# Ternary feed-forward network: mean of squares and scaling of the root made by GpSimd instead of VectorE

## The diff under test

GpSimd now makes the mean of squares, waits for it, makes the power -1/2 of it as before, and multiplies that root by two scales of the token, `up_scale` and `up_full`. VectorE no longer makes the mean of squares nor scales `largest`, and its drain between the two is gone; `h_max` and `h_scale` take the scaled roots in place of the root. `h_scale` has one factor fewer. VectorE waits for the two products where it waited for the root.

```diff
+    rms_up, rms_full = sb("rms_up", [P, TILES]), sb("rms_full", [P, TILES])
+    rms_scaled = g.sem("tf_rms_scaled")
...
             nc.gpsimd.tensor_tensor(out=hw[t % 2], in0=h[t % 2], in1=m.ln_weight[:],
                                     op=ALU.mult).then_inc(weighted, 1)
+            at = slice(t, t + 1)
+            pool.wait_ge(squared, t + 1)
+            nc.gpsimd.tensor_scalar(mean_sq[:, at], squares[:, at], inputs.square_scale[:, at], RMS_EPS,
+                                    ALU.mult, ALU.add).then_inc(mean_done, 1)
             pool.wait_ge(mean_done, t + 1)
-            nc.gpsimd.tensor_tensor(out=rms[:, t:t + 1], in0=mean_sq[:, t:t + 1], in1=m.minus_half[:],
+            nc.gpsimd.tensor_tensor(out=rms[:, at], in0=mean_sq[:, at], in1=m.minus_half[:],
                                     op=ALU.pow).then_inc(rms_done, 1)
+            pool.wait_ge(rms_done, t + 1)
+            nc.gpsimd.tensor_tensor(out=rms_up[:, at], in0=rms[:, at], in1=inputs.up_scale[:, at],
+                                    op=ALU.mult).then_inc(rms_scaled, 1)
+            nc.gpsimd.tensor_tensor(out=rms_full[:, at], in0=rms[:, at], in1=inputs.up_full[:, at],
+                                    op=ALU.mult).then_inc(rms_scaled, 1)
...
         nc.vector.tensor_reduce(largest[:, at], hw[t % 2], AX.X, ALU.max, apply_absolute_value=True)
-        dve.wait_ge(squared, t + 1)
-        nc.vector.tensor_scalar(mean_sq[:, at], squares[:, at], inputs.square_scale[:, at], RMS_EPS,
-                                ALU.mult, ALU.add).then_inc(mean_done, 1)
-        dve.drain()
-        nc.vector.tensor_scalar(largest[:, at], largest[:, at], inputs.up_scale[:, at], None, ALU.mult)
 
     def scales(dve, t):
         at = slice(t, t + 1)
-        dve.wait_ge(rms_done, t + 1)
+        dve.wait_ge(rms_scaled, 2 * t + 2)
         dve.drain()
-        nc.vector.tensor_scalar(h_max[:, at], largest[:, at], rms[:, at], QUANT_EPS, ALU.mult, ALU.max)
+        nc.vector.tensor_scalar(h_max[:, at], largest[:, at], rms_up[:, at], QUANT_EPS, ALU.mult, ALU.max)
         dve.drain()
         nc.vector.reciprocal(h_inv[:, at], h_max[:, at])
         dve.drain()
-        nc.vector.tensor_scalar(h_scale[:, at], h_inv[:, at], rms[:, at], inputs.up_full[:, at],
-                                ALU.mult, ALU.mult).then_inc(scaled, 1)
+        nc.vector.tensor_scalar(h_scale[:, at], h_inv[:, at], rms_full[:, at], None,
+                                ALU.mult).then_inc(scaled, 1)
```

## The program it belongs to

```python
def activation_quant(x):                       # 8 bits, one scale per token
    s = 127 / jnp.clip(jnp.max(jnp.abs(x), axis=-1, keepdims=True), 1e-5, None)
    return jnp.clip(jnp.round(x * s), -128, 127) / s

def weight_quant(w):                           # -1, 0 or 1 times one scale
    s = 1.0 / jnp.clip(jnp.mean(jnp.abs(w)), 1e-5, None)
    return jnp.clip(jnp.round(w * s), -1.0, 1.0) / s

def bit_linear(x, w):
    return jnp.einsum('bsh,oh->bso', activation_quant(x), weight_quant(w))

def rms_norm(x, weight, eps=1e-6):
    var = jnp.mean(x * x, axis=-1, keepdims=True)
    return weight * (x * jax.lax.rsqrt(var + eps))

h = jax.nn.silu(bit_linear(x, w_gate)) * bit_linear(x, w_up)   # 256 -> 1024
h = rms_norm(h, ln_weight)
return bit_linear(h, w_down)                                   # 1024 -> 256
```

## Where the time went without the edit

| | |
|---|---|
| median of 3 runs | 736.52 us (736.5 to 737.62) |
| profiled execution | 737.57 us, span 735.1 us |
| VectorE (DVE) busy | 582.3 us, 79% of the span |
| TensorE (PE) busy | 667.5 us, 91% |
| ScalarE (ACT) busy | 421.5 us, 57% |
| GpSimd (POOL) busy | 383.5 us, 52% |
| from 220 to 236 us: PE, DVE, ACT, POOL busy | 12.82, 14.54, 13.60, 9.43 of 16.00 us |

### Its profile

How to read it: one execution, slowest core, us unless ns; L and a number is a source line. 1 busy time by engine, 2 the same in 40 slices (tenths; PEclk the granted TensorE clock), 3 DMA queues, 4 the chain that set the end, 5 groups by cost and what they waited for, 6 DMA issues and landing times. The chain is left out here.

```text
span 735.1 us, 15685 instructions
## 1 busy us (share of the span) xinstructions
PE 667.5 (91%) x5457; PEld 447.1 (61%) x5463; DVE 582.3 (79%) x1151; ACT 421.5 (57%) x1321; POOL 383.5 (52%) x337
## 2 busy tenths in 40 slices
PE   7998899997657799999997999699999999999986
PEld 4675677786325454444435776477767777777743
DVE  4568899776889866576768898988888898889777
ACT  2568778655768412322357885355656565665575
POOL 1502755282346253333696553566666778776411
PEclk9999999999989899999999999999999999999999
DMA  9564000220001024410000000023422121221001
GB/s 225 153 206 190 1 2 2 62 63 1 1 1 51 19 83 111 176 37 2 21 23 1 2 2 1 22 66 102 128 93 65 46 64 49 62 63 27 2 1 58
DMA packets 33589, 41.95 MB, mean 57 GB/s; under 512 B 15088, under 2 KB 23280, under 8 KB 32624
## 3 DMA queue, kind: packets, MB, share of 16 engines
q1 hardware_dynamic: 32288, 39.95, 18.2%
q10 hardware_dynamic: 1232, 1.11, 0.5%
HBM read 40.00 MB, written 1.05 MB: 56 GB/s over the span
## 5 line engine op out<-in xcount | busy, mean ns | idle before, releaser
L2562 POOL TENSOR_TENSOR ra_direct<-ra_direct,ra_crossed 128x512 f32<-128x512 f32 x64 | 81.3, 1271 | 71.2 <-DVE ra_crossed L2740 70.9
L2740 DVE SCALAR_TENSOR_TENSOR ra_crossed<-bank,ra_bias,ra_sin 64x512 f32<-64x512 f32 x128 | 96.0, 750 | 1.9
L1890 POOL TENSOR_TENSOR r_turned<-r_times_a,r_times_b 128x1024 f32<-128x1024 f32 x24 | 56.5, 2352 | 62.6 <-DVE r_times_b L2112 62.6
L853 POOL TENSOR_TENSOR c_probs<-c_probs,c_inverse 128x512 f32<-128x512 f32 x32 | 33.3, 1041 | 56.6 <-DVE c_inverse L880 56.6
L2696 ACT ACTIVATE ra_probs_t<-bank 64x256 f32<-64x256 f32 x64 | 24.2, 378 | 62.7 <-PE bank L2636 62.3
L2704 ACT ACTIVATE ra_probs<-ra_masked,ra_neg_max 128x64 f32<-128x64 f32 x128 | 43.0, 336 | 17.9 <-DVE ra_neg_max L2760 17.6
L2198 POOL TENSOR_TENSOR ra_w_lo<-ra_raw,ra_w_hi 128x768 f16<-128x768 f32 x32 | 52.8, 1649 | 0.0
L817 ACT ACTIVATE c_probs<-bank,c_neg_max 128x128 f32<-128x128 f32 x128 | 45.6, 384 | 11.5 <-DVE c_neg_max L871 11.4
L59 PE MATMUL bank<-xt_hi,ra_w_hi 128*128 128x512 f16 x128 | 49.1, 383 | 0.9 <-PEq L1833 0.9
L59 PE MATMUL bank<-xt_hi,ra_w_lo 128*128 128x512 f16 x128 | 49.0, 382 | 0.0
L59 PE MATMUL bank<-xt_lo,ra_w_hi 128*128 128x512 f16 x128 | 48.8, 381 | 0.0
(11 more groups left out here) (317 smaller groups left out, 2200.1 us busy)
## 6 DMA issues: line engine op xcount, KB each, us to landing
ra_raw<-l_attn_w_dram SPq DMA_DIRECT2D x32, 384.0 KB, 3.0
wq<-l_wq_dram SPq DMA_DIRECT2D x16, 256.0 KB, 3.3
wo<-l_wo_dram SPq DMA_DIRECT2D x16, 256.0 KB, 3.6
wkcq<-l_wkcq_dram SPq DMA_DIRECT2D x16, 192.0 KB, 3.2
ra_wo<-l_attn_wo_dram SPq DMA_DIRECT2D x1, 2048.0 KB, 11.0
wqr<-l_wqr_dram SPq DMA_DIRECT2D x16, 96.0 KB, 2.9
x_res<-x_dram ACTq DMA_DIRECT2D x4, 256.0 KB, 5.3
wkv<-l_wkv_dram SPq DMA_DIRECT2D x16, 64.0 KB, 2.8
```

Source lines behind the costliest of these rows:

```text
L853: nc.gpsimd.tensor_tensor(out=probs[u][:, at, :], in0=probs[u][:, at, :], in1=inverse[u][:, at].unsqueeze(2).broadcast_to([P, HP, L]), op= ...
L1890: nc.gpsimd.tensor_tensor(out=turned[k % 3][:], in0=times_a[k % 2][:], in1=times_b[k % 2][:], op=ALU.add).then_inc(rotated, 1)
L2562: nc.gpsimd.tensor_tensor(out=direct[e][k][:], in0=direct[e][k][:], in1=crossed[k][:], op=ALU.add).then_inc(roped, 1)
L2740: ins = nc.vector.scalar_tensor_tensor(dst[out_lo:out_lo + rows].rearrange("p t (b s) -> p (t b) s", b=2), src[lo:lo + rows], bias[e][lo:l ...
```

## A guess before measuring

VectorE was taken to set the ternary network's pace, about 5.46 us a tile without idle time. Of at most 8 x 0.43 = 3.4 us, 0.38 us a tile, 3.0 us, was counted, nearly all reaching the end: 733.5 us, range 732.4 to 736.2.

## Measured

Change in run time: -0.46%.

| | before | after |
|---|---|---|
| median | 736.52 us (735.0 to 738.11, 5 runs) | 733.45 us (730.26 to 734.99, 5 runs) |
| ratio | | 0.9954, 95% interval 0.9934 to 0.9974 |
| span of the profiled execution | 735.1 us | 730.4 us |
| first reduction to last integers in the ternary network | 47.11 us | 43.31 us |

The kernel is faster by 3.07 us in the medians; the interval allows 1.9 to 4.9 us. The last row of the table is the sharpest measure of the change: it runs from the start of the first reduction (`tf_largest`) to the start of the last instruction that makes integers (`tf_h_int`), and it lost 3.80 us. It is one execution of each kernel, but within each trace the distance between two later reductions repeats to 0.02 us.

A forecast was written before the change was run, and what follows sets the result against it.

The forecast's parts named there:

- 0.43 us a tile: VectorE between reduction and integers: without the two column instructions and drain, integers start 0.43 us earlier, 3.4 us at most.
- The loop through GpSimd: GpSimd's product of h with norm weights waits for VectorE's multiplication after the integers; loop shrinks by the same 0.43 us.
- 1.8 us for the four small instructions: GpSimd's mean, power and two products with handovers: 0.24 + 0.1 + 0.87 + 0.1 + 0.24 + 0.24 us.
- window of 2.7 us: On GpSimd, from the end of its large product (222.87) to h_max, about 225.56 after the shift; the moved work fits.
- The prediction's other side: Small GpSimd instructions each cost a contended power, 3.8 us; VectorE waits 1.1 us a tile; about 742 us; slower: 0.08.
- The term of 0.38 us a tile: Gain counted per tile in the ternary network, in place of 0.43 us, for ScalarE's small slack; 3.0 us in all.
- ScalarE's chain: Rounding, integers, transposes, copy, squares: claimed to have almost no slack left at the shorter period, so 0.38 us a tile counted.

## Afterwards

### Why the prediction was right

The prediction was 733.5 us (732.4 to 736.2), by taking 0.43 us a tile from VectorE of which 0.38 would last. Measured were 733.45 us against 736.52 us before, ratio 0.9954 (0.9934 to 0.9974). The mechanism held; that the median came within 0.1 us of the forecast is luck, since the interval of the ratio alone allows 1.9 to 4.9 us and the stretch that was changed lost 3.80 us in the traces.

**Main cause.** Two column instructions and the drain between them (the order to VectorE to finish what it has before it goes on) left VectorE. They stood between the reduction that gives the largest value and the instruction that makes the integers, in a part of the tile where VectorE was the last to be ready. Integers started 1.56 us behind the start of the reduction before, 1.12 us after. The distance from one tile's reduction to the next fell by 0.39 to 0.45 us in all seven cases (later tiles 5.46 to 5.04 us), and the stretch from the first reduction to the last integers fell from 47.11 to 43.31 us. With both columns and the drain put back on VectorE as work that nobody reads, and GpSimd left as changed, the stretch was 46.92 us and the kernel took 736.95 us beside 736.94 us for the kernel before. So 3.61 of the 3.80 us come and go with them.

**Busy time was not the price.** The prediction read the cost from starts and not from durations: two instructions of 0.2 us, but 0.43 us from the start of the first to the start of the integers. That held. Moving only the mean of squares gave 0.14 us a tile, less than its 0.20 us: it had started 0.08 us before the reduction ended, and the multiplication by `up_scale` behind it moved up from 0.21 to 0.07 us behind the end of the reduction. That multiplication and the drain ahead of it account for 0.30 us.

**The loop through GpSimd moves along.** GpSimd's product of h and the norm weights waits for a VectorE multiplication that follows the integers. In the later tiles it started 2.49 us behind the start of the reduction instead of 2.91 us, and 5.04 instead of 5.46 us apart, and its wait for VectorE was 0.64 us before and 0.63 us after.

**An early root is not what helped.** The power on GpSimd became shorter (median 0.54 for 0.87 us) and earlier, which looks like a cause. With the mean of squares put ahead of the reduction on VectorE, so that the power was just as short and early, the distances between tiles added up to 42.80 us, exactly as before, and the ratio of the times was 0.9994 (0.9973 to 1.0015).

**GpSimd had room.** The prediction estimated 1.8 us for the four small instructions with their handovers, in a window of 2.7 us. They took 222.82 - 220.99 = 1.83 us. That the sums agree is luck in part, for the parts were otherwise: the power 0.54 and not 0.87 us, the first product 0.19, the second 0.72 us, since it now runs beside the integers. The estimate also let this work start as the large product ends; it starts 0.21 us later, when ScalarE has summed the squares. The window held both. The prediction's other side, 3.8 us of small work and about 742 us, did not occur. Even two more powers in each tile, 2.48 us in all, left the time at 733.93 us, ratio 0.995 (0.9932 to 0.9969).

**Where it was off.** The term of 0.38 us a tile was too low: the first seven tiles gave 0.42 us each (2.96 / 7), and the last 0.84 us. The prediction took off 0.05 us because ScalarE's chain would have almost no slack left. The slack did shrink, from 0.50 to 0.06 us between the end of ScalarE's rounding and the start of the integers, but it did not run out, and the 0.43 us came through. ScalarE's copy of the transposed h waits for the transposes, and so for the integers, and moved up with them; these are the copies, first in the kernel before, then in the changed one:

```profile
226.01 1.02 ACT L1560 ACTIVATE tf_h_t<-bank 128x1024 bf16<-128x1024 bf16 x1 [0.74 <-PE bank L1494]
```

```profile
223.49 1.02 ACT L1571 ACTIVATE tf_h_t<-bank 128x1024 bf16<-128x1024 bf16 x1 [0.31 <-PE bank L1505]
```

What ScalarE did use up is a gain that the prediction did not count. `h_scale` on VectorE got 0.06 us shorter, and VectorE waited 0.06 us longer for ScalarE's `big_hi` further on, which its instruction `big_lo` reads (0.15 us before, 0.21 us after). So VectorE did not go from one instruction to the next all the way round, as the prediction had it: from the integers to `big_lo` the way through the transposes on TensorE and ScalarE's copy and `big_hi` ends last, 2.83 us before and 2.84 us after, and only the instructions outside it were worth their time.

The 0.84 us of the last tile are 0.43 us for the columns, 0.06 us for `h_scale`, which counts there, and about 0.33 us that the prediction did not see: in the kernel before, VectorE's integers came 0.46 us behind the column ahead of them and not 0.14 us. The wait ended about as the power on GpSimd ended, but it came back at the same length when the columns were put back on VectorE and the power stayed early, with GpSimd idle at that moment. So it is not explained by the power, and its cause stays open. The stretch gave 3.80 us where 3.0 were forecast; the medians gave 3.07 us. The interval of the ratio, 1.9 to 4.9 us, holds both, so whether anything of the 3.80 us is lost behind the stretch is not settled by the times.

Behind the stretch the two traces agree: from the last integers to the first rotation of the next stage (`r_times_a`) it is 10.71 us in both, at a granted clock of 0.83 and 0.84. The stage behind started earlier by what this one gained. The spans of the two traces differ by 4.7 us, but 0.42 us of that stand before the first reduction, ahead of anything the change touches, and the rest of about 0.5 us behind this point; these can't be put down to the change. That stretch does vary by itself: with the columns put back it was 11.46 us, at a granted clock of 0.70.

### What to carry to other kernels

Where one engine goes from instruction to instruction without idle time, the smallest column instruction on it costs its place in the chain, and a drain costs more: read the cost from start to start around them and not from busy time. Where the way through another engine ends last, as for `h_scale` here, a shorter instruction gives nothing. A piece moved to a second engine is free as long as it ends before the first engine asks; compare the window with the chain of small instructions, and look for what the two engines cost each other where they overlap. An instruction that also got faster or earlier is not thereby the cause: put the removed work back alone, and speed the other up alone.

### What the runs showed of the hardware

VectorE's integers (128 x 1024, f32 to bf16, 0.68 us) hold small instructions of GpSimd. Before, the power started at 224.47, ahead of the integers at 224.62, and ended only with them, after 0.86 instead of 0.54 us:

```profile
224.47 0.86 POOL L1439 TENSOR_TENSOR tf_rms<-tf_mean_sq,minus_half 128x1 f32<-128x1 f32 x1 [1.60 <-DVE tf_mean_sq L1601]
...
224.62 0.68 DVE L1627 TENSOR_SCALAR tf_h_int<-l_raw_ffn 128x1024 bf16<-128x1024 f32 x1
```

After, a product of one column took 0.72 us instead of 0.19 us and ended at 222.82, as the integers ended at 222.77. The clearest case is in the last tile of the kernel with the mean of squares early on VectorE. A power of four columns, which takes 1.02 us in the changed kernel, started 0.75 us ahead of the integers and ended only with them, while the integers took their usual time:

```profile
241.46 1.47 POOL L110 TENSOR_TENSOR all_rstd<-all_var,minus_half 128x4 f32<-128x4 f32 x1
...
242.21 0.68 DVE L1627 TENSOR_SCALAR tf_h_int<-l_raw_ffn 128x1024 bf16<-128x1024 f32 x1
```

Beside the reduction the small instructions ran at their short times: power 0.54 us, mean of squares 0.27 us.

The Trainium skill, page "SBUF — State Buffer", section "Who interferes with whom", says that VectorE in its two-port modes and GpSimd contend for a shared pair of ports, that a reduction never does, and that whoever issues first has the pair for the whole instruction while the other blocks. The traces agree with blocking (ends within 0.05 us of each other) and with the free reduction. They differ on who goes first, if the start of a record is the issue: powers that started 0.15 and 0.75 us ahead of the integers were held all the same, and the integers took 0.68 us as ever. When within its record a GpSimd instruction takes the ports, the traces do not show.
